# Norms of the first and the last tile with f32 products, half of their scaling on ScalarE, and FC1's first block in another order

### Which function is being tuned?

```python
src2 = local_window_attn(src, ...)             # 4 cascaded heads, depthwise 5x5 conv on q, projection
x = layernorm_cf(src + src2, norm1_w, norm1_b) # over the 256 channels of each pixel
h = conv1x1(x, Wfc1, bfc1)                     # 256 -> 2048
h = gelu(h)
h = conv1x1(h, Wfc2, bfc2)                     # 2048 -> 256
return layernorm_cf(x + h, norm2_w, norm2_b)

def layernorm_cf(x, w, b):
    u = x.mean(1); s = ((x - u) ** 2).mean(1)
    return w * (x - u) / sqrt(s + 1e-6) + b
```

### What was edited?

For the first tile's norm 1 and the last tile's norm 2 the sum of the halves and its split (steps 0 to 2) are left out; the mean comes from two f32 products of y (or r) itself. The reciprocal deviation isn't split: one f32 diagonal (kept in the free buffer z[1]) and one f32 product. The multiplication goes in two halves (steps 8 and 9); ScalarE scales the first half and VectorE the second. Three positions in the queues move: the first mean product of TensorE by one step (LN0 + 3 to LN0 + 2), the last product too (LN0 + 7 to LN0 + 6). FC1's very first block takes the four products of z's upper part first, and only then waits for the remainder. The last tile is stored in two contiguous halves.

```diff
-LN0_PROJ, LN0_STATS, LN0_SQUARE = (LN0, LN0 + 1), (LN0 + 3, LN0 + 5, LN0 + 7), LN0 + 4
-LN0_VEC = {LN0 + 1: ("add0",), LN0 + 2: ("add1", 0), LN0 + 3: (1, 2), LN0 + 4: (3,), LN0 + 5: (4,), LN0 + 6: (5,),
-           LN0 + 7: (6, 7), LN0 + 8: (8,), LN0 + 9: (9, 10), LN0 + 10: (11, 12)}
+LN0_PROJ, LN0_STATS, LN0_SQUARE, LN0_HALF = (LN0, LN0 + 1), (LN0 + 2, LN0 + 5, LN0 + 6), LN0 + 4, LN0 + 8
+LN0_VEC = {LN0 + 1: ("add0",), LN0 + 2: ("add1",), LN0 + 4: (3,), LN0 + 5: (4,), LN0 + 6: (5,),
+           LN0 + 7: (6,), LN0 + 8: (8, 9), LN0 + 9: (10,), LN0 + 10: (11, 12)}
+PARTS_STEPS = (0, 1, 2, 7)
+def direct(p, which):
+    return (p, which) in ((0, 1), (NTILES - 1, 2))
+def norm_steps(p, which):
+    return [n for n in range(13 if which == 1 else 11) if not (direct(p, which) and n in PARTS_STEPS)]
...
+            def store_last_tile():
...
+                for half in range(KT):
+                    if half == 0:
+                        await_(a_aff, 2)
+                    else:
+                        await_(v_l2, steps_before(NTILES - 1, 2, 11))
+                    sp.dma_start(outs[k][p - FIRST[k]][:, half * T:(half + 1) * T], r[:, half * T:(half + 1) * T]).then_inc(s_out, 16)
...
-                    pe.matmul(out[:, 0:T], mean_w[:, :], tsum_hi[which - 1][:, 0:T], start=True, stop=False)
-                    mm = pe.matmul(out[:, 0:T], mean_w[:, :], tsum_lo[which - 1][:, 0:T], start=False, stop=True)
+                    if direct(p, which):
+                        for kk in range(KT):
+                            mm = pe.matmul(out[:, 0:T], mean_w[:, :].bitcast(F32), kt3(y if which == 1 else r, T)[:, kk, :], start=kk == 0, stop=kk == KT - 1)
...
+                elif direct(p, which):
+                    mm = pe.matmul(out[:, 0:T], mean_w[0:q, :].bitcast(F32), rdiag_f[0:q, 0:T], start=True, stop=True)
...
                 if f == 0:
-                    pe.wait_ge(v_l1, p * 13 + 13)
+                    pe.wait_ge(v_l1, steps_before(p, 1, 12 if p == 0 else 13))
...
+                products = [(k, w, x) for k in range(KT) for w, x in ((w1h, zh), (w1h, zl), (w1l, zh))]
+                if b == 0:
+                    products.sort(key=lambda product: product[2] is zl)
+                for k, w, x in products:
+                    if b == 0 and n == 2 * KT:
+                        pe.wait_ge(v_l1, steps_before(p, 1, 13))
...
+            def half_scaled(p, which):
+                src, dst, names = (y, z[0], ("n1w", "n1b")) if which == 1 else (r, r, ("n2w", "n2b"))
+                T = tokens(p)
+                act.wait_ge(v_l1 if which == 1 else v_l2, steps_before(p, which, 9))
+                act.activation(kt3(dst, T)[:, 0, :], kt3(src, T)[:, 0, :], ACT.Identity, bias=col(names[1], 0), scale=col(names[0], 0)) \
+                    .then_inc(a_aff, 1)
...
+                    elif step in (8, 9) and direct(p, which):
+                        dve.wait_ge(stat, p * 3 + 3)
+                        ins = dve.tensor_tensor(v[:, step - 8, :], v[:, step - 8, :], out[:, 0:T], ALU.mult)
...
                 pool.tensor_tensor(rcol[w][0:q, :], vcol[w][0:q, :], minus_half[0:q, :], ALU.pow).then_inc(done, 1)
+                if direct(p, which):
+                    return
```

More of the change, by code:

```diff
@@ L101, with steps_before, powers_before @@
 LN0 = UNITS - 8
-LN0_PROJ, LN0_STATS, LN0_SQUARE = (LN0, LN0 + 1), (LN0 + 3, LN0 + 5, LN0 + 7), LN0 + 4
-LN0_VEC = {LN0 + 1: ("add0",), LN0 + 2: ("add1", 0), LN0 + 3: (1, 2), LN0 + 4: (3,), LN0 + 5: (4,), LN0 + 6: (5,),
-           LN0 + 7: (6, 7), LN0 + 8: (8,), LN0 + 9: (9, 10), LN0 + 10: (11, 12)}
+LN0_PROJ, LN0_STATS, LN0_SQUARE, LN0_HALF = (LN0, LN0 + 1), (LN0 + 2, LN0 + 5, LN0 + 6), LN0 + 4, LN0 + 8
[6 more added lines that the diff above has]
+    return [n for n in range(13 if which == 1 else 11) if not (direct(p, which) and n in PARTS_STEPS)]
+def steps_before(p, which, n=0):
+    done = sum((0 if which == 1 else 2) + len(norm_steps(q, which)) for q in range(p))
+    return done + (0 if which == 1 else 2) + sum(1 for m in norm_steps(p, which) if m < n)
+def powers_before(p, which):
+    return sum(1 if direct(q, which) else 3 for q in range(p))
 FC2_LAG = 3
@@ L292, in build @@
         tsum = sb("tsum1", [P, TM]), relu[0][:, :, :].rearrange("p a n -> p (a n)")
+        rdiag_f = z[1]
         tsum_hi, tsum_lo = both("tsum_hi", [P, TM], F32R), both("tsum_lo", [P, TM], F32R)
@@ L328, in build @@
         p_proj, p_h, p_c = sem("projected"), sem("hidden"), sem("fc2_block")
-        p_l1, p_l2 = sem("norm1_stats"), sem("norm2_stats")
+        p_l1, p_l2, a_aff = sem("norm1_stats"), sem("norm2_stats"), sem("half_scaled")
         a_qp, a_q, a_k, a_v = sem("q_padded"), sem("q_copied"), sem("k_copied"), sem("v_copied")
@@ L407, in store_out @@
                         .then_inc(s_out, 16)
+            def store_last_tile():
+                T, p = tokens(NTILES - 1), NPAIRS - 1
+                assert TILES[-1] == [(p, h, 0, window(p), h * window(p)) for h in range(2)]
+                k = KIND_OF[p]
+                for half in range(KT):
[4 more added lines that the diff above has]
+                    sp.dma_start(outs[k][p - FIRST[k]][:, half * T:(half + 1) * T], r[:, half * T:(half + 1) * T]).then_inc(s_out, 16)
             def load_proj(j):
@@ L501, in _ @@
                 await_(stored, 32)
-            await_(v_l1, 11)
+            await_(v_l1, steps_before(0, 1, 11))
+            await_(a_aff, 1)
             residual(1)
@@ L508, in _ @@
                 if c >= 1:
-                    await_(v_l2, c * 13)
-                    store_out(c - 1)
+                    if c < NTILES:
+                        await_(v_l2, steps_before(c - 1, 2, 11))
+                        store_out(c - 1)
+                    else:
+                        store_last_tile()
                 if c + 2 < NTILES:
-                    await_(v_l1, (c + 1) * 13 + 11)
+                    await_(v_l1, steps_before(c + 1, 1, 11))
                     residual(c + 2)
@@ L638, in stats @@
                 out = stats_bank(p, which)
-                at = (3, 5, 8) if which == 1 else (5, 7, 10)
-                pe.wait_ge(steps, p * 13 + at[step])
+                if step == 0 and which == 1 and direct(p, which):
+                    pe.wait_ge(v_y, (p + 1) * KT)
+                else:
+                    pe.wait_ge(steps, steps_before(p, which, (3, 5, 8)[step]))
                 if step == 0:
@@ L650, in stats @@
                         pe.wait_ge(a_pt, UNITS)
-                    pe.matmul(out[:, 0:T], mean_w[:, :], tsum_hi[which - 1][:, 0:T], start=True, stop=False)
-                    mm = pe.matmul(out[:, 0:T], mean_w[:, :], tsum_lo[which - 1][:, 0:T], start=False, stop=True)
+                    if direct(p, which):
+                        for kk in range(KT):
+                            mm = pe.matmul(out[:, 0:T], mean_w[:, :].bitcast(F32), kt3(y if which == 1 else r, T)[:, kk, :], start=kk == 0, stop=kk == KT - 1)
+                    else:
+                        pe.matmul(out[:, 0:T], mean_w[:, :], tsum_hi[which - 1][:, 0:T], start=True, stop=False)
+                        mm = pe.matmul(out[:, 0:T], mean_w[:, :], tsum_lo[which - 1][:, 0:T], start=False, stop=True)
                 elif step == 1:
@@ L675, in fc1 @@
                 n = 0
[L676 to L680, removed]
+                products = [(k, w, x) for k in range(KT) for w, x in ((w1h, zh), (w1h, zl), (w1l, zh))]
[4 more added lines that the diff above has]
+                        pe.wait_ge(v_l1, steps_before(p, 1, 13))
+                    mm = pe.matmul(hid[f % 2][:, 0:T], w[:, k, f * P:(f + 1) * P], x[:, k, :],
+                                   start=n == 0, stop=n == 3 * KT - 1)
+                    n += 1
                 mm.then_inc(p_h, 1)
@@ L687, in fc2 @@
                     if f == 0 and p > 0:
-                        pe.wait_ge(v_l2, (p - 1) * 13 + c + 1)
+                        pe.wait_ge(v_l2, steps_before(p - 1, 2) - 1 + c)
                     for n, (w, x) in enumerate(((w2h, h_hi), (w2h, h_lo), (w2l, h_hi))):
@@ L825, in square @@
             def square(p, which):
-                steps, src, done, at = (v_l1, y, a_sq1, 4) if which == 1 else (v_l2, r, a_sq2, 6)
+                steps, src, done, at = (v_l1, y, a_sq1, 4) if which == 1 else (v_l2, r, a_sq2, 4)
                 n = KT * tokens(p)
-                act.wait_ge(steps, p * 13 + at)
+                act.wait_ge(steps, steps_before(p, which, at))
                 act.activation(sq[:, 0:n] if which == 1 else sq2[:, 0:n], src[:, 0:n], ACT.Square).then_inc(done, 1)
+            def half_scaled(p, which):
[4 more added lines that the diff above has]
+                    .then_inc(a_aff, 1)
             def gelu(p, f):
@@ L862, in _ @@
                     square(0, 1)
+                if s == LN0_HALF:
+                    half_scaled(0, 1)
             for p in range(NTILES + 1):
@@ L871, in _ @@
                         square(p + 1, 1)
```

(37 more changed lines are left out.)

### What did one profiled run look like?

How to read it: one execution, slowest core, us unless ns; L and a number is a source line. 1 busy time by engine, 2 the same in 40 slices (tenths; PEclk the granted TensorE clock), 3 DMA queues, 4 the chain that set the end, 5 groups by cost and what they waited for, 6 DMA issues and landing times.

```text
span 530.0 us, 8978 instructions; the slowest of 8 cores (524.6 to 530.0 us)
## 1 busy us (share of the span) xinstructions
PE 478.9 (90%) x2868; PEld 415.9 (78%) x2868; DVE 322.0 (61%) x865; ACT 298.2 (56%) x625; POOL 291.0 (55%) x360
## 2 busy tenths in 40 slices
PE   4588888888789879999999999999999999999981
PEld 3488777777678779998888888888888888888981
DVE  8889999998799782364344536444743564252443
ACT  4479889898789664543544354435434443544540
POOL 5888888886555214554455454546453644454541
PEclk9689999999899999999999999999999999999995
DMA  8645454554223513011002101110200020001010
GB/s 206 155 110 117 108 151 119 106 118 99 49 70 78 137 41 78 1 40 41 0 2 69 40 0 40 39 40 1 74 5 24 1 61 1 0 1 39 2 41 22
DMA packets 33676, 30.85 MB, mean 58 GB/s; under 512 B 5499, under 2 KB 27899, under 8 KB 33629
## 3 DMA queue, kind: packets, MB, share of 16 engines
q1 hardware_dynamic: 33629, 30.27, 22.8%
HBM read 16.15 MB, written 6.89 MB: 43 GB/s over the span
## 4 chain that ended last, share of the span: by engine, by line
PE 70%; DVE 15%; DMA 4%; ACT 4%; issue 3%; SPq 1%; POOL 1%; DVEq 0%; ACTq 0%
PE bank L678 27%; PE bank L691 26%; DVE conv L913 5%; PE bank L629 3%; DVE nscore L955 3%; PE bank L598 3%; DMA room<-room 3%; PE bank L530 2%; PE bank L655 2%; PE bank L568 2%; ACT prob L795 2%; PE bank L581 1%; PE bank L658 1%; DVE room L940 1%; SPq L452 1%
## 5 line engine op out<-in xcount | busy, mean ns | idle before, releaser
L1191 POOL TENSOR_TENSOR room<-x_in,h_hi 128x504 fp32r<-128x504 f32 (+2 forms) x112 | 140.3, 1253 | 158.2 <-ACT x_in L841 81.2
L838 ACT ACTIVATE h_hi<-bank,vecs 128x504 fp32r<-128x504 f32 (+2 forms) x112 | 72.1, 644 | 172.9 <-PE bank L678 172.8
L691 PE MATMUL bank<-h_hi,w2h 128*128 128x504 f32 (+2 forms) x224 | 82.9, 370 | 0.1
L691 PE MATMUL bank<-room,w2h 128*128 128x504 f32 (+2 forms) x224 | 82.9, 370 | 0.0
L691 PE MATMUL bank<-h_hi,w2l 128*128 128x504 f32 (+2 forms) x224 | 82.8, 370 | 0.0
L841 ACT ACTIVATE x_in<-bank,vecs 128x504 f32<-128x504 f32 (+2 forms) x112 | 71.2, 636 | 0.0
L598 PE MATMUL bank<-vt,probt 98*98 98x98 f32 x576 | 62.8, 253 | 0.0
L795 ACT ACTIVATE prob<-nscore,nmax 98x196 f32<-98x196 f32 x144 | 57.9, 453 | 4.0 <-DVE nmax L955 3.0
L678 PE MATMUL bank<-room,w1h 128*128 128x504 f32 x192 | 59.9, 393 | 0.0
L598 PEld LDWEIGHTS bank<-vt,probt 98*98 98x98 f32 x576 | 56.8, 170 | 0.0
L568 PE MATMUL bank<-room 128*98 128x392 f32 x72 | 31.3, 435 | 27.2 <-DVE nmax L955 17.0
(11 more groups left out here) (122 smaller groups left out, 926.0 us busy)
## 6 DMA issues: line engine op xcount, KB each, us to landing
x_in<-in_xa SPq DMA_DIRECT2D x12, 294.0 KB, 3.9
room<-room SPq DMA_DIRECT2D x24, 147.0 KB, 2.5
room<-room SPq DMA_DIRECT2D x36, 98.0 KB, 2.0
relu_d<-relu SPq DMA_DIRECT2D x18, 147.0 KB, 3.5
proj_in<-relu_d SPq DMA_DIRECT2D x9, 168.0 KB, 2.8
y<-in_xr SPq DMA_DIRECT2D x9, 168.0 KB, 2.9
out<-r SPq DMA_DIRECT2D x9, 168.0 KB, 2.4
y<-in_xr SPq DMA_DIRECT2D x6, 196.0 KB, 3.0
```

The source lines that it names most:

```text
L691: mm = pe.matmul(acc[c][:, 0:T], w[:, f, c * P:(c + 1) * P], x[:, (p * FB + f) % HRING, 0:T], start=f == 0 and n == 0, stop=f == FB - 1 an ...
L838: act.activation(h_hi[:, b % HRING, 0:T], hid[f % 2][:, 0:T], ACT.Gelu, bias=col("b1", f)).then_inc(a_g, 1)
L1191: pool.tensor_tensor(h_lo[:, b % HRING, 0:T], h_f[b % 3][:, 0:T], h_hi[:, b % HRING, 0:T].bitcast(F32), ALU.subtract).then_inc(g_hl, 1)
```

### How fast was the old version?

| | before |
|---|---|
| time, median of 3 runs | 533.71 us (531.47 to 534.29) |
| profiled execution, its own time | 531.86 us |
| its span on the slowest core (core 5) | 530.0 us |
| spans of the other cores | 524.6 to 527.1 us |
| granted TensorE clock, core 5 | 0.969 of 2.4 GHz |
| TensorE busy | 478.9 us (90%) |
| VectorE busy | 322.0 us (61%) |
| ScalarE busy | 298.2 us (56%) |
| GpSimd busy | 291.0 us (55%) |

### What did the forecast say?

Between first tile's norm 1 and last tile's norm 2 it took FC1, GELU and FC2 as the untouched bound; tail 1.9 us and head 0.3 us sum to about 2.2 us, giving 531.4 us, range 528.9 to 533.5.

### Did it help?

Run time went down by 0.71%.

The changed kernel takes 529.33 us (median of 7 runs) against 533.71 us: a ratio of 0.9929 with a 95% interval of 0.9903 to 0.9956, so 2.3 to 5.2 us less, 3.8 at the middle.

The account below looks back on a forecast made before the run.

Parts of the forecast that it names:

- its 2.2 us: Whole kernel: the total gain forecast from last tile's norm 2 and first tile's norm 1, near the half-per-cent threshold.
- the outcome that it gave 0.40 (faster by over 0.5%): Whole kernel: the case that the change makes it faster by over 0.5%, chance 0.40.
- the one that it gave 0.55: Whole kernel: the case that the time stays within 0.5% of before, chance 0.55.
- The tail gains 1.9 us.: Last tile's norm 2, followed only by a store: shorter mean, reciprocal, scaling and store save 1.9 us together.
- the mean, 0.8 us forecast: Last tile's norm 2: dropping the 1.35 us from sum to first mean product, against dearer f32 products, nets about 0.8 us.
- From the power to the multiplication, 0.4 forecast: Last tile's norm 2: rcol_hi and rdiag_lo go, some 0.8 us; the low-clock f32 product costs about 0.4 us more.
- Multiplication and scaling, 0.4 forecast: Last tile's norm 2: multiplication only cut in two, but ScalarE scales half the channels beside VectorE, gaining about 0.4 us.
- The store, 0.3 forecast: End of the last tile: the first half's store leaves earlier, worth perhaps 0.3 us.
- The f32 products cost 1.1 to 1.2 us for two at the full clock.: TensorE, last tile's mean: two f32 products of 288 columns take about 1.1 to 1.2 us against some 0.6 before.
- FC1 gains the 0.98 us of z_lo.: Before FC1's first product: FC1 no longer waits for z_lo, which took 0.98 us and ended that wait.
- In the head, the earlier places of the mean product and of the last product in TensorE's queue cost an estimated 0.9 and 1 us.: First tile's norm 1: mean product holds attention's last units about 0.9 us; last product delays VectorE's next work, estimated 1 us.
- The head gains 0.3 us.: First tile's norm 1, which FC1's first block waits for: after the queue costs, 0.3 us of gain is counted.

### Why was the prediction right in its range and wrong in its head?

The main cause of the 3.8 us is the last tile's norm 2 and its store: from the read of FC2's sums to the end every core takes 2.0 to 2.5 us less (14.91 us became 12.55 at the median); changed alone they gave a ratio of 0.9938. The rest comes from the slowest core: TensorE no longer waits idle for z_lo, the remainder of z, ahead of FC1, and no core loses 1.2 to 1.55 us there to a clock of 1.2 GHz. The forecast of 531.4 us had nothing of this second part. On a core that keeps the full clock its 2.2 us come close to the 2.0 measured (2.4 less 0.4) by luck: 0.5 too little in the tail and 0.7 too much in the head cancel. With the second part 529.33 us lies 0.4 us above the lower end of its range, and the gain of 0.7% is the outcome that it gave 0.40 (faster by over 0.5%), not the one that it gave 0.55.

- *The tail gains 1.9 us.* Right in mechanism, 0.5 us short. The terms on the two slowest cores (before, after), in the forecast's order: the mean, 0.8 us forecast, 0.62 measured (2.02 us from the end of the read of the sums to the subtraction, 1.40 after). From the power to the multiplication, 0.4 forecast, 0.30 measured (2.35 and 2.05 us); the f32 product at the low clock took 0.48 us more than the two that it replaces. Multiplication and scaling, 0.4 forecast, 0.28 measured (1.69 and 1.41 us), since VectorE still works through both halves and one scaling. The store, 0.3 forecast, 0.83 measured (3.35 us from the last scaling's end to the end, 2.52 after); with the old store put back alone this stretch took 3.35 us again. And a term that was not forecast: the eight products for the variances took 0.68 us at 2.4 GHz where they had taken 1.12 at 1.2 GHz. That term came, on one of them in part, on the five cores whose tail took 12.4 to 12.6 us and not on the three with 12.8 to 12.9. On core 3, 0.62 + 0.30 + 0.28 + 0.83 + 0.44 is 2.47 us, the whole difference from core 5 before (14.91 to 12.44).
- *The f32 products cost 1.1 to 1.2 us for two at the full clock.* Nearly right: 1.24 us for two of 288 columns. A 392-column f32 product held TensorE 0.69 us at 2.4 GHz, an fp32r one 0.18. The Trainium skill's page "FP8 and Floating Point Precision" (section "TensorE Precision Notes") counts four passes for true f32. The trace agrees, with a ratio of 3.8.
- *FC1 gains the 0.98 us of z_lo.* Right for its first product: with FC1's old order put back alone it came 1.01 us later (15.86 against 14.85 us after the last addition to y). But the block then waits for z_lo after four products, and 0.3 us of it went again (from FC1's first product to the read of the last sums 316.57 us became 316.86).
- *In the head, the earlier places of the mean product and of the last product in TensorE's queue cost an estimated 0.9 and 1 us.* Right in direction. With the mean product in front of attention's last units the subtraction starts 0.53 us later after the last addition to y (3.27 to 3.80 us); this is read from the trace, no run put it back alone. The last product's place cost 1.13 us: with it alone moved back by one step, the head took 13.72 us instead of 14.85, and the kernel 526.90 us (a ratio of 0.9898).
- *The head gains 0.3 us.* This step failed. The terms that the forecast names don't add up to it: 0.98 for z_lo and 0.4 for the scaling that moves to ScalarE, less 0.9 and 1 for the queue, are a loss of 0.5 us. On a core that keeps the full clock the head and the stretch behind it do lose 0.4 us (0.10 and 0.29). On the slowest core of a run they gain: with the first tile's half of the change alone the kernel took 531.02 us, a ratio of 0.9973. The prediction summed one core's waits and asked neither what TensorE's idle time ahead of FC1 does to its clock nor whether the slowest of eight cores is often one that met the lower clock. The trace of before had it on its slowest core: FC1's first eleven products followed each other by 0.33 us where later ones took 0.18.

That the idle time before FC1 is what matters is shown by the runs: with FC1's old order, in three kernels with different norms (one execution of each), 11 of 24 cores met the lower clock as FC1 began or shortly after; with the new order, in five kernels, none of 40. The wait that the new order takes away is 1.10 us on every core, so it lets the clock fall and doesn't make it fall; what picks the core is open. The Trainium skill's page "TensorE: Matmul & The Clock Gate" (section "What's actually happening") has TensorE at 1.2 GHz after idle time and at 2.4 after sustained work, with a moment of change that differs from run to run. The trace agrees, with 0.51 and 1.00 of 2.4 GHz and cores that differ at the same wait.

The two halves, measured alone, add up to more (3.3 and 1.4 us) than the whole (3.8), within their intervals. The first tile's f32 norm itself brought nothing: with FC1's new order and the old norm the head took 13.75 us, with the new norm and its last product moved back 13.72, with the change as it stands 14.85.

### What carries over to other kernels?

Where a norm ends a kernel and nothing hides it, fewer hand-overs between engines can be worth more than cheaper products on TensorE (here 0.62 and 0.30 us gained with dearer products), and the store's form is a term of its own (0.8 us). Before an instruction moves up in an in-order queue, list what stands behind it and who waits for that. With several cores, sum the path on all of them: a wait that seems worth a microsecond may also decide which cores lose more to a lower clock, and the slowest one sets the time.

### What did the hardware show that was not expected?

- TensorE's clock fell on 11 of 24 cores around an equal wait of 1.10 us ahead of FC1, with TensorE at work for 2.90 of the 5.04 us up to FC1's first product on core 5; some 3.5 us of FC1 then ran at 1.2 GHz, at a price of 1.2 to 1.55 us to the end.
- At the end the clock stays up longer with the f32 products of the mean: it fell 3.1 to 6.3 us after FC2's last product on the 48 cores of the kernels with the new norm 2 (median 4.8), and 1.9 to 5.3 us after it on the 16 with the old one (median 3.3). So the variance products still ran at 2.4 GHz on five of eight cores. The products of the mean are longer (1.24 us instead of 0.53) and also come sooner (1.04 us after FC2's last product instead of 2.37); the runs don't show which of the two counts.
- The last store of 288 KB, as two contiguous halves, took 288 packets instead of 544, and its two issues 0.83 us instead of 1.18. The first half's issue starts before the last scaling has ended, too (526.41 against 526.61 us); the runs don't separate the two effects.
